# An eighth of the maxima tiles of the second attention taken as a difference of two key halves on ScalarE and VectorE

## The diff under test

In units 1 to 15, four of the 32 A tiles (numbers 4, 13, 20 and 29) have their first bank filled with the product of the queries and the difference of two 512-key chunks (KD) in place of the product with the first chunk. ScalarE writes the positive part of it, less a per-head step of the bias, to SBUF; VectorE adds the second bank (the second chunk) and takes the maximum, in one operation over 512 columns. The difference is made once, on GpSimd, split into three parts and brought to its rows by 12 transfers, ahead of those of the last three query chunks.

```diff
+def differs(u, k):
+    jj, par, qt, half_ = a_unit_tile(u, k)
+    return u >= 1 and half_ == 0 and qt == (1, 3)[par]
...
@@ SyncE, operands_second
                 second_parts(1, (2, 3), k1_in[1])
+                sp.wait_ge(turned[2], NC)
+                sp.wait_ge(kd_made, 1)
+                for par in range(2):
+                    r0 = 64 * par
+                    for i in range(NPAIR):
+                        sp.dma_start(KD[r0 + i:r0 + HD * NPAIR:NPAIR, :, :],
+                                     d_parts[par:P:2, PAIRS[i][1], :]).then_inc(kd_in, 16)
                 second_parts(0, (1, 2, 3), q1_rest_in)
@@ TensorE, a_piece
+                if i == 0 and differs(u, k):
+                    if difference_place(u, k) == 0:
+                        pe.wait_ge(kd_in, 16 * 2 * NPAIR)
+                    pe.matmul(ps[:, 2 * (k % 2), :], QA1[r0:r0 + ROW_BIAS, j, q0:q0 + P],
+                              KD[r0:r0 + ROW_BIAS, j, :], start=True, stop=True).then_inc(d_made, 1)
+                    return
@@ TensorE, ahead of the units
+            pe.wait_ge(step_in, 32)
+            pe.matmul(ps[:, 5, 0:H], step_rows[:, 0:P], step_rows[:, P:P + 2 * H:2], start=True, stop=True)\
+              .then_inc(step_made, 1)
@@ ScalarE
+            def excess(u, k):
+                n = difference_place(u, k)
+                jj, par, qt, half_ = a_unit_tile(u, k)
+                h = 2 * (2 * (u % G) + jj) + par
+                act.wait_ge(d_made, n + 1)
+                if n >= 2:
+                    last = [i for i in range(32) if differs(1, i)][(n - 2) % 4]
+                    act.wait_ge(a_read[1], 32 * (1 + (n - 2) // 4) + last + 1)
+                act.activation(above[:, n % 2, :], ps[:, 2 * (k % 2), :], ACT.Relu, bias=step_back[:, h:h + 1]).then_inc(above_ready, 1)
...
             for u in range(NU):
                 for kt in range(NT):
+                    excess_beside(u, AHEAD + 2 * kt)
                     exp_tile(u, kt, PAIR_TURN[0])
                     exp_tile(u, kt, PAIR_TURN[1])
                     if kt == SUM_LAG - 1 and u >= 1:
                         keep_unit(u - 1)
+                    excess_beside(u, AHEAD + 2 * kt + 1)
                     exp_tile(u, kt, PAIR_TURN[2])
                     exp_tile(u, kt, PAIR_TURN[3])
@@ VectorE, reduce_tile
+                if differs(u, k):
+                    n = difference_place(u, k)
+                    v.wait_ge(above_ready, n + 1)
+                    v.tensor_tensor_reduce(larger, above[:, n % 2, :], ps[:, 2 * (k % 2) + 1, :], 1.0, -3e38,
+                                           ALU.add, ALU.max, rawmax[:, u % 2, col:col + 1]).then_inc(a_read[1], 1)
+                    return
@@ GpSimd, ahead of the units' maxima
+            whole, other = d_terms[:, 0, :], d_terms[:, 1, :]
+            chain.up(g_.tensor_tensor(whole, part(1, HIGH, 0), part(1, MID, 0), ALU.add))
+            do(g_.tensor_tensor(other, part(1, HIGH, 1), part(1, MID, 1), ALU.add))
+            chain.up(g_.tensor_tensor(whole, whole, part(1, LOW, 0), ALU.add))
+            do(g_.tensor_tensor(other, other, part(1, LOW, 1), ALU.add))
+            do(g_.tensor_tensor(whole, whole, other, ALU.subtract))
+            do(g_.tensor_copy(d_parts[:, HIGH, :], whole))
...
+            g_.tensor_tensor(d_parts[:, LOW, :], other, d_parts[:, MID, :], ALU.subtract).then_inc(kd_made, 1)
```

More of the change, by code:

```diff
@@ L100, in a_unit_tile, with difference_place @@
     return left // 8, par, left // 2 % 4, left % 2
+def differs(u, k):
+    jj, par, qt, half_ = a_unit_tile(u, k)
+    return u >= 1 and half_ == 0 and qt == (1, 3)[par]
+def difference_place(u, k):
+    return 4 * (u - 1) + sum(differs(u, i) for i in range(k))
 def max_column(u, k):
@@ L153, in build @@
         k_parts = big[:, 3 * T // 2:3 * (T + WK) // 2].bitcast(BF16).rearrange("p (i n) -> p i n", i=3)
+        beside = 3 * (T + WK) // 2
+        d_parts = big[:, beside:beside + 3 * CHUNK // 2].bitcast(BF16).rearrange("p (i n) -> p i n", i=3)
+        d_terms = big[:, beside + 3 * CHUNK // 2:beside + 3 * CHUNK // 2 + 2 * CHUNK].rearrange("p (b n) -> p b n", b=2)
+        step_rows = sb("step_rows", [3, P + 2 * H], BF16)
+        step_back = sb("step_back", [P, H])
         vflat = sb("vflat", [P, 6 * CHUNK])
@@ L167, in build @@
         xhat = ring[:, WK:WK + 2 * CHUNK].rearrange("p (b t c) -> p b t c", b=2, t=TPC)
+        KD = ring[:, WK + 32:WK + 32 + 4 * CHUNK].bitcast(BF16).rearrange("p (j n) -> p j n", j=8)
+        above = ring[:, 0:2 * CHUNK].rearrange("p (b n) -> p b n", b=2)
+        larger = ring[:, 2 * CHUNK:3 * CHUNK]
         resid = ring[:, WK + 2 * CHUNK:WK + 4 * CHUNK].rearrange("p (b n) -> p b n", b=2)
@@ L263, in build @@
         k1_in = [sem(f"k1_in{n}") for n in range(2)]
+        kd_made = sem("kd_made")
+        kd_in = sem("kd_in")
+        step_in = sem("step_in")
+        step_made = sem("step_made")
+        step_ready = sem("step_ready")
+        d_made = sem("d_made")
+        above_ready = sem("above_ready")
         zeroed = [sem(f"zeroed{n}") for n in L]
@@ L335, in _ @@
             weight(bp[:, :], a["bp_rows"], w2_in)
+            weight(step_rows[:, 0:P], a["ones"][:, 0, 0:P], step_in)
+            weight(step_rows[:, P:P + 2 * H].rearrange("p (h n) -> p h n", n=2),
+                   a["kbias1"][:, :, PAD + CHUNK:PAD + CHUNK + 2], step_in)
             def rows_first():
@@ L662, in b_tile @@
                 ring_free(r)
+                if r == 1:
+                    pe.wait_ge(step_ready, 1)
                 j, r0 = 2 * (u % G) + hh // 2, 64 * (hh % 2)
@@ L961, in _ @@
             act.wait_ge(q1_rest_in, 16 * 2 * NPAIR)
+            act.wait_ge(kd_in, 16 * 2 * NPAIR)
             def exp_tile(u, kt, hh):
@@ L986, in keep_unit, with excess_beside @@
                 act.activation(OT[:, g, qc * CHUNK:(qc + 1) * CHUNK], ps[:, 6, :], ACT.Copy).then_inc(o_kept[1], 1)
+            def excess(u, k):
[7 more added lines that the diff above has]
+                act.activation(above[:, n % 2, :], ps[:, 2 * (k % 2), :], ACT.Relu, bias=step_back[:, h:h + 1]).then_inc(above_ready, 1)
+            def excess_beside(u, k):
+                u, k = u + 1 + k // 32, k % 32
+                if u < NU and differs(u, k):
+                    excess(u, k)
+            act.wait_ge(step_made, 1)
+            act.activation(step_back[:, :], ps[:, 5, 0:H], ACT.Copy, scale=-1.0).then_inc(step_ready, 1)
+            act.wait_ge(step_ready, 1)
             keep_rows(0)
+            for k in range(AHEAD):
+                excess_beside(0, k)
             for u in range(NU):
                 for kt in range(NT):
+                    excess_beside(u, AHEAD + 2 * kt)
                     exp_tile(u, kt, PAIR_TURN[0])
@@ L1458, in _ @@
               .then_inc(bp_added, 1)
+            g_.wait_ge(low_ready[1], 4)
+            g_.wait_ge(high_ready[1], 4)
+            g_.wait_ge(mid_ready[1], 4)
+            whole, other = d_terms[:, 0, :], d_terms[:, 1, :]
[5 more added lines that the diff above has]
+            do(g_.tensor_copy(d_parts[:, HIGH, :], whole))
+            do(g_.tensor_tensor(other, whole, d_parts[:, HIGH, :], ALU.subtract))
+            do(g_.tensor_copy(d_parts[:, MID, :], other))
+            g_.tensor_tensor(d_parts[:, LOW, :], other, d_parts[:, MID, :], ALU.subtract).then_inc(kd_made, 1)
             base = chain.n
```

## The program it belongs to

```python
def _L1_attn_ref(x, Wq, Wk, Wv, Wp, bp):        # x: 1 x 2048 x 128
    H, D = 16, 8
    SCALE = D ** (-0.5)
    q = (x @ Wq.T).reshape(B, N, H, D).transpose(0, 2, 1, 3)
    k = (x @ Wk.T).reshape(B, N, H, D).transpose(0, 2, 1, 3)
    v = (x @ Wv.T).reshape(B, N, H, D).transpose(0, 2, 1, 3)
    rel = (jnp.arange(N)[None, :] - jnp.arange(N)[:, None]).astype(jnp.float32)
    bias = alibi_slopes(H)[:, None, None] * rel
    score = jnp.einsum('bhnd,bhmd->bhnm', q, k) / SCALE + bias[None]
    attn = jax.nn.softmax(score, axis=-1)
    out = jnp.einsum('bhnm,bhmd->bhnd', attn, v)
    return out.transpose(0, 2, 1, 3).reshape(B, N, C) @ Wp.T + bp

x = x + attn0(layernorm(x))    # banded attention, window 32
x = x + ffn0(layernorm(x))
x = x + _L1_attn_ref(layernorm(x), ...)
x = x + ffn1(layernorm(x))     # routed experts
```

## Baseline

| | |
|---|---|
| time, median of 3 runs | 984.4 us (984.19 to 986.37) |
| the profiled execution: time, span | 985.06 us, 983.3 us |
| its mean granted TensorE clock | 0.922 |
| busy in the span: TensorE matmul | 861.3 us (88%) |
| VectorE | 778.8 us (79%) |
| ScalarE | 666.4 us (68%) |
| GpSimd | 80.5 us (8%) |
| from 600 to 700 us: TensorE, VectorE, ScalarE | 96.47, 97.11, 87.00 us |

### Profiler output for the unedited kernel

How to read it: one execution, slowest core, us unless ns; L and a number is a source line. 1 busy time by engine, 2 the same in 40 slices (tenths; PEclk the granted TensorE clock), 3 DMA queues, 4 the chain that set the end, 5 groups by cost and what they waited for, 6 DMA issues and landing times. The chain is left out here.

```text
span 983.3 us, 18967 instructions
## 1 busy us (share of the span) xinstructions
PE 861.3 (88%) x7240; PEld 279.9 (28%) x7240; DVE 778.8 (79%) x1019; ACT 666.4 (68%) x1336; POOL 80.5 (8%) x262
## 2 busy tenths in 40 slices
PE   3667676678999999999999999999999999987997
PEld 1345465431111111111111111111111111136457
DVE  5544447669999999999999999999999998035743
ACT  2434535540488888888888888888888888965320
POOL 6022203220000000000000000000000000002000
PEclk9767968765599999999999999999999999997999
DMA  3333001042000000000000000000000000010001
GB/s 104 91 95 86 7 2 25 24 137 95 2 1 2 2 1 2 3 1 2 2 1 2 1 2 2 1 2 2 1 2 2 1 2 1 2 55 1 1 11 33
DMA packets 19498, 19.79 MB, mean 20 GB/s; under 512 B 4100, under 2 KB 16516, under 8 KB 19396
## 3 DMA queue, kind: packets, MB, share of 16 engines
q1 hardware_dynamic: 18544, 18.39, 6.3%
q10 hardware_dynamic: 864, 0.20, 0.1%
HBM read 4.50 MB, written 1.05 MB: 6 GB/s over the span
## 5 line engine op out<-in xcount | busy, mean ns | idle before, releaser
L1213 DVE TENSOR_REDUCE rawmax<-ps 128x1 f32<-128x1024 f32 x512 | 602.2, 1219 | 16.5 <-PE ps L644 12.5
L969 ACT ACTIVATE QA<-ps 128x512 f32<-128x512 f32 x1024 | 529.1, 624 | 79.5 <-PE ps L665 76.7
L644 PE MATMUL ps<-KA,QA 51*128 51x512 bf16 x1024 | 323.3, 401 | 26.2 <-DVE rawmax L1213 10.7
L665 PE MATMUL ps<-QA,KA 54*128 54x512 bf16 x1024 | 335.9, 386 | 3.7 <-ACT QA L969 1.5
L676 PE MATMUL ps<-QA,vflat 128*9 128x512 f32 x2048 | 268.5, 596 | 3.4 <-ACT QA L969 1.3
L644 PEld LDWEIGHTS ps<-KA,QA 51*128 51x128 bf16 x1024 | 59.8, 95 | 366.0 <-DVE rawmax L1213 334.8
L665 PEld LDWEIGHTS ps<-QA,KA 54*128 54x128 bf16 x1024 | 73.8, 93 | 106.3 <-ACT QA L969 101.8
L1428 POOL TENSOR_TENSOR minus_max<-zero,rowmax 128x16 f32<-128x16 f32 x16 | 3.6, 223 | 606.9 <-DVE rowmax L1223 606.9
L1112 DVE TENSOR_REDUCE rawmax<-ps 128x8 f32<-128x768 f32 x32 | 29.5, 954 | 26.2 <-PE ps L519 26.1
L676 PEld LDWEIGHTS ps<-QA,vflat 128*9 128x9 f32 x2048 | 30.4, 88 | 65.3 <-issue 50.4
L904 ACT ACTIVATE KA<-ps 128x768 f32<-128x768 f32 x32 | 26.0, 812 | 32.7 <-PE ps L540 32.2
(11 more groups left out here) (152 smaller groups left out, 627.9 us busy)
## 6 DMA issues: line engine op xcount, KB each, us to landing
QA<-big SPq DMA_DIRECT2D x60, 64.0 KB
KA<-big SPq DMA_DIRECT2D x24, 128.0 KB
QA<-big SPq DMA_DIRECT2D x12, 192.0 KB
KA<-big SPq DMA_DIRECT2D x24, 66.0 KB
KA<-big SPq DMA_DIRECT2D x24, 64.0 KB
X<-in_x SPq DMA_DIRECT2D x4, 256.0 KB, 3.9
QA<-mrow SPq DMA_DIRECT2D x64, 3.0 KB
out<-X SPq DMA_DIRECT2D x4, 256.0 KB, 2.3
```

The source lines that it names most:

```text
L644: mm = pe.matmul(ps[:, 2 * (k % 2) + i, :], QA1[r0:r0 + ROWS_A, j, q0:q0 + P], KA1[r0:r0 + ROWS_A, j, k0:k0 + CHUNK], start=True, stop=True)
L665: pe.matmul(ps[:, ring_bank(r), :], KA1[r0:r0 + ROWS_B, j, PAD + kt * P:PAD + (kt + 1) * P], QA1[r0:r0 + ROWS_B, j, q0:q0 + CHUNK], start= ...
L969: act.activation(PR1[:, (kt % 4) * HG + hh, :], ps[:, ring_bank(r), :], ACT.Exp, scale=HD ** 0.5)\
L1213: v.tensor_reduce(rawmax[:, u % 2, col:col + 1], ps[:, 2 * (k % 2):2 * (k % 2) + 2, :], AX.XY, ALU.max)\
```

## On the chip

New time over old: 1.0198, so slower.

| | before | after |
|---|---|---|
| time, median | 985.4 us (984.2 to 987.2, 4 runs) | 1006.2 us (1003.6 to 1006.6, 4 runs) |
| the profiled execution: time, span | 985.06 us, 983.3 us | 1003.56 us, 1001.8 us |
| VectorE busy | 778.8 us | 753.1 us |
| ScalarE busy | 666.4 us | 697.9 us |

The ratio is 1.0198, with a 95% interval of 1.017 to 1.0227: 19.5 us slower by the ratio. The two medians stand 20.8 us apart. The forecast was 1006.0 us.

What follows compares the result with a forecast made beforehand. A ScalarE and TensorE loop of about 2.38 us, as long as VectorE's, was taken to bound the second attention. Added ScalarE operations cost 1.44 us per unit, 21.6 us for 15 units: 984.4 + 21.6 = 1006.0 us, range 994 to 1014.

Steps and rivals of the forecast that it cites:

- What bounds the stage: Second attention: not VectorE's contiguous reads alone; a ScalarE and TensorE loop without VectorE takes about 2.38 us as well.
- a loop just as long: Second attention: ScalarE's first exponential, TensorE's last B tile, sums of about 1 us, next B tile; about 2.38 us.
- The sign in the trace before: At a finished unit's copy: group starts 2.58 us later, the next 2.37 us after; VectorE waits 0.21 us at 343.81.
- The relief: VectorE's maxima: four of 32 reads per unit halved, at most 4 x 0.6 = 2.4 us, counted as worth nothing.
- The operations on the loop (tiles 13 and 29): Two added ScalarE operations per unit, directly ahead of the group's first exponential: 0.52 us each.
- The operations in the group's middle (tiles 4 and 20): Two added ScalarE operations per unit, where the 0.31 us wait takes part, as with the unit's copy: 0.20 us each.
- The free set-up: Differences on GpSimd and their transfers run under the first unit's maxima; counted free.
- The range: Whole kernel: 994 to 1014 us around 1006.0 us; chances faster 0.09, same 0.04, slower 0.87.
- the other side: VectorE's read sets the pace, ScalarE's idle time takes the operations: 30 us go, about 955 us; chance of faster 0.09.

## Review

### Why the prediction was right, and which of its terms were off

The change takes work from VectorE in an eighth of the maxima tiles and gives ScalarE one operation for each. The kernel became 19.5 us slower (ratio 1.0198, 1.017 to 1.0227), and the main cause is the place of ScalarE's operation in a loop between ScalarE and TensorE: with the 60 operations taken out, and the first bank of those tiles with them, the kernel took 986.2 us, ratio 1.0003. Of the rise of 1.37 us per unit, 2 x 0.57 = 1.14 us come from the two operations (tiles 13 and 29) that stand ahead of the exponential for which TensorE waits; with the change made for the other two tiles alone the kernel took 988.7 us.

**What bounds the stage.** The forecast said that VectorE's contiguous reads are not the bound, although they fill 97% of the time (97.11 of the 100 us from 600 to 700 us), and that a loop just as long runs beside them: first exponential of a group, last B tile, sums, next B tile, 2.38 us. This held. With every one of VectorE's reads halved in 15 of 16 units, VectorE stood idle for 1.09 us of each step, and the step stayed at 2.38 us; the kernel went from 985.7 to 981.9 us, where VectorE as the bound would have given about 908. Two reads of 1.19 us make a loop of 2.38 us as well, and two loops of equal length look like one bound, that of the engine without gaps. The sign in the trace before was the one step in which ScalarE has an extra operation, the copy of a finished unit: the step grew by 0.19 us, VectorE caught up and waited, and the next steps were not shorter than 2.38 us.

**The relief is worth nothing.** Forecast 0 of at most 2.4 us per unit; measured, by the kernel with lighter reads in those tiles and no ScalarE operations, nothing within its interval (0.9981 to 1.0024). VectorE's work per tile did fall by about the 0.6 us of the forecast: the new read of 512 columns holds VectorE for 0.61 us, the old one of 1,024 for 1.19. For a float32 tensor_tensor addition the Trainium skill, in "VectorE: DVE Perf Modes", section "The TRN2 errata — SBUF-src ops pay a fixed extra latency per instruction", has (N + 151) / 0.96 ns, which is 691 ns for N = 512. The operation here is another, which also takes a maximum and reads one operand from PSUM; its main instruction is recorded with 688 ns, near that figure.

**The operations on the loop (tiles 13 and 29).** Forecast 0.52 us each, a quarter of the 2.06 us that four exponentials take from the first start to the last end; measured 2.95 - 2.38 = 0.57 us each. The size was a tenth too small: the new operation, which has a bias column, holds ScalarE for 0.59 us (504.72 to 505.31). An exponential holds it for less than the forecast's 0.52, as the end of one overlaps the next: six in a row take 3.06 us and one alone 0.60, so (3.06 - 0.60) / 5 = 0.49 us from start to start.

**The operations in the group's middle (tiles 4 and 20).** Forecast 0.20 us each, on the grounds that the unit's copy, with the same idle time of 0.31 us, cost that much; measured 0.08 and 0.15 us. Two steps of that reasoning were off. The copy does not stand in the group's middle: ScalarE has it between the same two exponentials as the operation of tile 13, ahead of the group's first. It cost 0.19 us there and the new operation 0.57, because the copy's input, the finished sums, was ready while ScalarE waited for the next B tile (the copy started at 340.73, the sums ended at 339.62 + 1.05 = 340.67), whereas the product that the new operation reads is made beside that B tile, both at 504.30, and so none of the idle time can take it. And the idle time is larger than 0.31 us: four exponentials of 0.49 us leave 2.38 - 1.96 = 0.42 us of a step. At tile 20 the operation holds ScalarE for 0.57 us (513.40 to 513.97), of which 0.42 fit in and 0.15 are left, as measured. These are readings of the traces; no run gave the operation of tile 13 its input earlier. Why tile 4 costs 0.08 us and not 0.15 is open.

Together the two in the middle are 0.23 us and not 0.40; this outweighs the term before, so that 2 x 0.57 + 0.15 + 0.08 = 1.37 us per unit stand against the forecast's 1.44. That the forecast of 1006.0 us lies 0.2 us from the median after is luck in part: the two misses have opposite signs, and the forecast started from 984.4 us, where the median before is now 985.4. With these two tiles alone the kernel took 988.7 us, ratio 1.0031 (1.0006 to 1.0056), about 3 us, where 0.20 us each would have made 6.

**The free set-up.** GpSimd worked 10 us more and 12 transfers were added. The transfers were issued from 215.9 to 223.9 us, under the first unit's maxima (to 247.3 us), as forecast; GpSimd's work, from 200.2 to 211.5 us, lies mostly just ahead of them. The kernel with all of this and without the ScalarE operations is as fast as before within its interval of about 2 us.

**The range, and the other side.** About 955 us, if VectorE were the bound, were given nearly one chance in ten (0.09 for faster); the kernel with halved reads rules that bound out. What the page after would suggest instead is VectorE's 40.5 us of idle time, all of it behind ScalarE's output. With that wait taken out the kernel took 1006.8 us, the same as with it. The wait becomes real only once the loop is relieved: with the operation of tiles 13 and 29 moved behind the group's first exponential, their steps fell to 2.40 us, but VectorE's later start made the steps behind them 2.77 us, and the kernel took 1002.0 us; without the wait it took 996.0 us. I had forecast 993 us for the move with the wait, having forgotten that VectorE would get the tile half a microsecond later (it waits 1.35 us for it and not 0.83) in a step that it fills. So an operation of ScalarE's does not cost the same wherever it stands, and the engine that reads its output has a part in where it can stand.

That no ScalarE table is loaded for the new function, relu, is seen in the trace: it has five table loads before and five after, in each kernel one at the start of the exponentials and none behind it until the attention's end. The Trainium skill, "ScalarE: Activation LUTs", section "Table sets: the hidden batching unit", says that relu is in every set. For the set that is loaded for the exponentials, in which relu runs here, the trace agrees.

### What to carry to other kernels

An engine that is busy without gaps need not be the bound: follow one step through all engines and add up every loop that closes; if a second loop has the same length, relief for the first is worth nothing. The sign is a disturbed step, in which the busy engine catches up, waits, and the next steps are still no shorter; the test is to cut that engine's work alone. An operation given to an engine with idle time costs by its place and by when its input is ready: here 0.57 us ahead of the operation that another engine waits for, with an input made no sooner than that operation's own, 0.19 us in the same place for a copy whose input was ready before, and 0.08 to 0.15 us in the group's middle. Count idle time from start to start and not from the recorded durations, which overlap. Before moving an operation, look also at who waits for its output.

### What the runs showed of the hardware that I had not expected

- ScalarE's Relu with a bias column, 128x512 float32 from PSUM to SBUF, shows 688 ns and holds ScalarE for 0.57 to 0.59 us; the exponential of the same shape shows about 600 ns and holds it for 0.49, and the unit's copy without a bias for 0.50 (340.73 to 341.23). Whether the bias, the function or the place of the output makes the difference was not tried.
- The fused add and maximum on VectorE appears as two instructions, 0.69 us and 0.08 us for reading its accumulator, and holds VectorE for 0.61 us (505.55 to 506.16).
- Executions differ mostly ahead of the stage studied. The last reduction of the first unit's maxima starts between 244.7 and 253.6 us in the profiles of these eight kernels, while the units' steps repeat to 0.01 us from unit to unit, but for single ones (2.66 us for 2.38 once in the kernel before); a change of 3 us is seen in the steps sooner than in the time.
